# A gated scan of two directions with its schedule of five engines written anew

### What is the reference?

```python
def _gated_scan(gate_f, u_f):
    def step(s, gu):
        g, u = gu
        s = g * s + (1.0 - g) * u
        return (s, s)
    _, ys = lax.scan(step, jnp.zeros_like(u_f[0]), (gate_f, u_f))
    return ys
h = _group_norm(x, gn_w, gn_b)
gate = jax.nn.sigmoid(jnp.einsum('oc,bchw->bohw', gate_w, h) + gate_b[None, :, None, None])
u = jnp.einsum('oc,bchw->bohw', upd_w, h) + upd_b[None, :, None, None]
hw = _gated_scan(gate.transpose(3, 0, 1, 2), u.transpose(3, 0, 1, 2))
hw = hw.transpose(1, 2, 3, 0)
hh = _gated_scan(gate.transpose(2, 0, 1, 3), hw.transpose(2, 0, 1, 3))
hh = hh.transpose(1, 2, 0, 3)
x = x + hh
...
xn = layer_norm(x.transpose(0, 2, 3, 1), norm1_w, norm1_b).transpose(0, 3, 1, 2)
```

### Which lines change?

The scan block gets a new order on every engine. One step of a schedule now touches chunks at fixed distances: DVE drives and scans chunk k and normalises chunk k-2, ACT makes the gates of k+1, PE runs up to two chunks ahead. The order runs on over the ends of the pairs, with the first and last four chunks of a pair written out and a loop over the rest. There are four input buffers instead of two. The folded weights and the biases of all four pairs are made once, ahead of the loop. The drive is written back into the PSUM bank of the update product and scanned from there. The drives and width scans of a chunk come in two halves. The product between the scans comes in two halves on POOL, which also takes over the copy of the carried row. The splitting of the reciprocal deviation into three bf16 parts is written with two casts and two fused operations. In the diff, lines that are taken out are left out: they are those of the function printed above.

```diff
+def reciprocal_parts(dve, k, rstd, high, rest, middle, parts, less, part_step, rstd_done):
+    dve.wait_ge(part_step, k * 4 + 1)
+    dve.tensor_copy(high[:, :], rstd[:, :]).then_inc(part_step, 1)
+    dve.wait_ge(part_step, k * 4 + 2)
+    dve.scalar_tensor_tensor(rest[:, :], high[:, :], less[:, 0:1], rstd[:, :], ALU.mult, ALU.add).then_inc(part_step, 1)
+    dve.wait_ge(part_step, k * 4 + 3)
+    dve.tensor_copy(middle[:, :], rest[:, :]).then_inc(part_step, 1)
+    dve.wait_ge(part_step, k * 4 + 4)
+    dve.scalar_tensor_tensor(parts[:, :], middle[:, :], less[:, 1:2], rest[:, :], ALU.mult, ALU.add).then_inc(rstd_done, 1)
...
+        x_in = [m.sb(f"sc_x{s}", [P, SPAN]) for s in range(4)]
...
         feed = m.sb("sc_feed", [P, S, ROWS + 1])
...
+        high, middle, parts = (m.sb(f"sc_{part}", [P, P], BF16) for part in ("high", "middle", "parts"))
+        part_mask, less = m.sb("sc_part_mask", [P, PARTS]), m.sb("sc_less", [P, 2])
         w_raw = m.sb("sc_w_raw", [P, 2, P])
+        w_fold = [m.sb(f"sc_w_fold{a}", [P, 2, P]) for a in range(n_pairs)]
         b_raw = m.sb("sc_b_raw", [P, 2])
+        bias = [m.sb(f"sc_bias{a}", [P, 2]) for a in range(n_pairs)]
...
+        spread32 = square[:, :].rearrange("p (j q) -> p j q", j=LNJ)
...
+        def schedule(eng, step):
+            def static(first, last):
+                for k in range(first, last):
+                    step(lambda d, k=k: (k + d if 0 <= k + d < N else None, (k + d) % 4,
+                                         min(max(k + d, 0), N - 1) // NCH))
+            static(-2, 0)
+            for a in range(n_pairs):
+                static(a * NCH, a * NCH + 4)
+                with eng.Fori(a * NCH // 4 + 1, (a + 1) * NCH // 4 - 1) as i:
+                    for s in range(4):
+                        step(lambda d, s=s: (i * 4 + (s + d), (s + d) % 4, a))
+                static((a + 1) * NCH - 4, (a + 1) * NCH)
+            static(N, N + 3)
+        def on(chunk, work, *which):
+            k, slot, a = chunk
+            if k is not None:
+                work(k, slot, a, *which)
...
+                with sp.Fori(0, n_pairs) as a:
+                    with sp.Fori(0, NCH // 4) as i:
+                        for s in range(4):
+                            sp.wait_ge(y_done, a * (2 * NCH) + (i * 8 + (2 * s + 2)))
+                            sp.dma_start(x_in[s][:, :], x_v[a, i * 4 + s, :, :]).then_inc(x_loaded[s], 16)
...
+                def gate_block(k, slot, a, b):
+                    if b == 0:
+                        pe.wait_ge(x_loaded[slot], (k // 4) * 16 + 16)
+                    pe.wait_ge(gates_done, k * BLKS + (b + 1))
+                    pe.matmul(ps_gate[b % 2][:, :], w_fold[a][:, 0, :], cols(x_in[slot], b), start=True,
+                              stop=True).then_inc(gate_mm, 1)
+                def update_block(k, slot, a, b):
+                    pe.wait_ge(scanned, k * BLKS + (b + 1))
+                    pe.matmul(ps_upd[b % 2][:, :], w_fold[a][:, 1, :], cols(x_in[slot], b), start=True,
+                              stop=True).then_inc(upd_mm, 1)
+                def centre(k, slot, a, b):
+                    if b == 0:
+                        pe.wait_ge(std_done, k + 1)
+                    if b % 2 == 0:
+                        pe.wait_ge(y_done, k * 2 + (b // 2 + 9))
+                    pe.wait_ge(squared, k * BLKS + (b + 1))
+                    pe.matmul(ps_center[b % 2][:, :], center[:, :], cols(y[slot % 2], b), start=True,
+                              stop=True).then_inc(center_mm, 1)
+                def spread_block(k, slot, a, b):
+                    if b == 0:
+                        pe.wait_ge(rstd_done, k + 2)
+                    pe.wait_ge(normed, k * BLKS + (b + 7))
+                    for j in range(BLK // P):
+                        ins = pe.matmul(ps_spread[b % 2][:, j * P:(j + 1) * P], spread[:, b * (BLK // P) + j, :],
+                                        parts[:, :], start=True, stop=True)
+                    ins.then_inc(spread_mm, 1)
+                def variance(k, slot, a):
                     pe.wait_ge(squared, k * BLKS + (BLKS + 2))
                     pack_variances(pe, ps_var, var_pack, square).then_inc(var_mm, 1)
+                def step(at):
+                    for b in (2, 3):
+                        on(at(0), update_block, b)
+                        on(at(1), gate_block, b)
+                    for b in (0, 2):
+                        on(at(-1), centre, b)
+                        on(at(-1), centre, b + 1)
+                        on(at(-2), spread_block, b)
+                        on(at(-2), spread_block, b + 1)
+                    on(at(-1), variance)
+                    on(at(1), update_block, 0)
+                    on(at(1), update_block, 1)
+                    on(at(2), gate_block, 0)
+                    on(at(2), gate_block, 1)
+                schedule(pe, step)
...
+                def gates(k, slot, a):
+                    s = slot % 2
                     act.wait_ge(down_done, k + 1)
+                    act.wait_ge(fed, k * 2 + 2)
                     for b in range(BLKS):
+                        act.wait_ge(gate_mm, k * BLKS + (b + 1))
                         act.activation(by_row(gate[s])[:, b * per_blk:(b + 1) * per_blk, :], rows(ps_gate[b % 2][:, :]),
+                                       ACT.Sigmoid, bias=bias[a][:, 0:1])
+                        act.activation(cols(keep[s], b), ps_gate[b % 2][:, :], ACT.Sigmoid, bias=neg_bias[a][:, 0:1],
                                        scale=-1.0).then_inc(gates_done, 1)
...
+                def squares(k, slot, a):
+                    act.wait_ge(var_mm, k + 1)
+                    act.wait_ge(normed, k * BLKS + BLKS)
                     for b in range(BLKS):
+                        act.wait_ge(center_mm, k * BLKS + (b + 9))
                         act.activation(cols(square, b), ps_center[b % 2][:, :], ACT.Square)
+                        act.activation(cols(centered[slot % 2], b), ps_center[b % 2][:, :], ACT.Identity,
                                        scale=ln_wb[:, 0:1]).then_inc(squared, 1)
+                    act.wait_ge(y_done, k * 2 + 10)
+                    act.dma_start(y_v[k // NCH, k % NCH, :, :], y[slot % 2][:, :]).then_inc(y_stored[slot % 2], 16)
+                def offset(k, slot, a):
+                    s = slot % 2
+                    act.wait_ge(normed, k * BLKS + (BLKS + 8))
+                    act.activation(xn[s][:, :], xn[s][:, :], ACT.Identity, bias=ln_wb[:, 1:2]).then_inc(xn_done, 1)
+                    act.wait_ge(xn_done, k + 1)
+                    act.dma_start(xn_v[k // NCH, k % NCH, :, :], xn[s][:, :]).then_inc(xn_stored[s], 16)
+                def deviation(k, slot, a):
                     act.wait_ge(var_mm, k + 2)
                     act.wait_ge(rstd_done, k + 1)
                     act.activation(std[:, :], ps_var[:, 0:P], ACT.Sqrt,
                                    bias=eps[:, 0:1]).then_inc(std_done, 1)
+                def step(at):
+                    on(at(1), gates)
+                    on(at(-1), squares)
+                    on(at(-3), offset)
+                    on(at(-1), deviation)
+                schedule(act, step)
...
+                def result(k, slot, a):
+                    s = slot % 2
                     pool.wait_ge(down_done, k + 3)
+                    pool.wait_ge(y_stored[s], k // 2 * 16 + 16)
+                    pool.wait_ge(center_mm, k * BLKS + BLKS)
                     for h in range(2):
                         some = slice(h * (ROWS // 2), (h + 1) * (ROWS // 2))
+                        pool.tensor_tensor(rows(y[s][:, :])[:, some, :], rows(x_in[slot][:, :])[:, some, :],
                                            by_row(down[s])[:, some, :], ALU.add).then_inc(y_done, 1)
+                def feeding(k, slot, a):
+                    s = slot % 2
+                    pool.wait_ge(down_done, k + 2)
+                    if isinstance(k, int) and k % NCH == 0:
+                        pool.memset(feed[:, :, 0], 0.0)
+                    else:
+                        pool.sem_inc(carry_seen, 1)
+                        pool.tensor_copy(feed[:, :, 0], down[1 - s][:, :, ROWS])
+                    if not isinstance(k, int) or k >= 2:
+                        pool.wait_ge(rstd_done, k)
+                    for h in range(2):
+                        some = slice(h * (ROWS // 2), (h + 1) * (ROWS // 2))
+                        pool.wait_ge(scanned, k * BLKS + (2 * h + 4))
+                        pool.tensor_tensor(by_row(feed)[:, some, :], rows(keep[s][:, :])[:, some, :],
+                                           rows(across[:, :])[:, some, :], ALU.mult).then_inc(fed, 1)
+                def step(at):
+                    on(at(-1), result)
+                    on(at(0), feeding)
+                schedule(pool, step)
...
+                def drive(k, slot, a, b):
```

(154 more changed lines are left out.)

108 lines of the change are left out of this document (13 added, 95 removed).

### What did one profiled run look like?

One profiled execution on the slowest core, in us unless ns is written; L12 is line 12 of the kernel. 1 busy time (PEld: TensorE's weight loads), 2 busy tenths in 40 slices (PEclk: granted clock), 3 DMA queues, 4 the chain that ended last, 5 costly groups with the idle time before them and its releaser, 6 DMA issues. The chain is left out here.

```text
span 21541.5 us, 317583 instructions
## 1 busy us (share of the span) xinstructions
PE 17783.7 (83%) x107478; PEld 12894.1 (60%) x107478; DVE 16367.2 (76%) x14109; ACT 11883.1 (55%) x14268; POOL 9600.1 (45%) x8076
## 2 busy tenths in 40 slices
PE   1766666888888788888888888888888889999998
PEld 0333334777777666666666666666666679983333
DVE  7999996444444899999999999999999952224444
ACT  0666665555555555555555555555555532237776
POOL 0444442111111566666666666666666620002222
PEclk9888888999999888998998989998889989999999
DMA  7333333333333111111111111111111135544444
GB/s 265 135 131 130 134 129 106 79 79 79 79 79 77 34 30 31 29 30 30 29 30 31 29 29 31 29 31 30 29 29 32 29 88 150 151 155 185 182 181 171
DMA packets 986304, 1796.33 MB, mean 83 GB/s; under 512 B 47889, under 2 KB 837009, under 8 KB 878674
## 3 DMA queue, kind: packets, MB, share of 16 engines
q1 hardware_dynamic: 528722, 1109.94, 17.0%
q10 hardware_dynamic: 456704, 674.29, 10.5%
HBM read 970.85 MB, written 813.21 MB: 83 GB/s over the span
## 5 line engine op out<-in xcount | busy, mean ns | idle before, releaser
L990 PE MATMUL df_ps_logit<-df_hidden,df_filter_w 65*128 (+1 forms) x28800 | 4845.9, 326 | 931.9 <-ACT df_terms L1037 795.9
L990 PEld LDWEIGHTS df_ps_logit<-df_hidden,df_filter_w 65*128 65x128 f32 x28800 | 4403.9, 200 | 1423.5 <-issue 1419.9
L1164 DVE TENSOR_REDUCE df_sums<-df_terms 128x1512 f32 (+1 forms) x1600 | 4832.4, 3020 | 0.0
L1037 ACT ACTIVATE df_terms<-df_ps_logit 128x1512 f32<-128x1512 f32 x1600 | 2289.3, 1431 | 3970.3 <-PE df_ps_logit L1000 3956.9
L1100 POOL TENSOR_TENSOR df_partial<-df_products 128x672 f32<-128x672 f32 x1600 | 2592.4, 1620 | 2779.2 <-DVE df_products L1160 2779.2
L1160 DVE TENSOR_TENSOR df_products<-df_terms,df_ps_window 128x1512 f32<-128x1512 f32 x1600 | 2754.2, 1721 | 132.0 <-ACT df_ps_window L1043 90.5
L981 PE MATMUL df_ps_conv<-df_plane,df_conv_w 128*64 128x168 f32 x28800 | 2797.4, 346 | 59.9 <-DMA df_plane<-polar_scratch 55.8
L1146 DVE TENSOR_REDUCE df_largest<-df_ps_logit 128x168 bf16<-128x1512 f32 x1600 | 2759.4, 1725 | 72.8 <-PE df_ps_logit L990 67.5
L981 PEld LDWEIGHTS df_ps_conv<-df_plane,df_conv_w 128*64 128x64 f32 x28800 | 2170.1, 155 | 998.2 <-issue 887.3
L806 DVE COPY fs_mirrored<-fs_by_col 128x256 f32<-128x256 f32 x1024 | 719.1, 748 | 2040.7 <-ACT fs_by_col L718 2039.9
L1434 POOL TENSOR_TENSOR ff_x<-ff_y,ff_x 128x512 f32<-128x512 f32 x512 | 645.0, 1270 | 3375.3 <-DMA ff_x<-image_scratch 1840.3
(11 more groups left out here) (174 smaller groups left out, 30596.7 us busy)
## 6 DMA issues: line engine op xcount, KB each, us to landing
df_plane<-polar_scratch SPq DMA_DIRECT2D x320, 486.0 KB, 6.1
filtered_scratch<-df_turned SPq DMA_DIRECT2D x320, 420.0 KB, 4.5
st_x<-in_x SPq DMA_DIRECT2D x64, 2048.0 KB, 7.6
sc_x<-in_x SPq DMA_DIRECT2D x128, 1024.0 KB, 4.9
y_scratch<-sc_y ACTq DMA_DIRECT2D x128, 1024.0 KB, 3.9
xn_scratch<-sc_xn ACTq DMA_DIRECT2D x128, 1024.0 KB, 3.9
fs_x<-xn_scratch SPq DMA_DIRECT2D x256, 512.0 KB, 4.6
image_scratch<-is_image ACTq DMA_DIRECT2D x256, 512.0 KB, 3.6
```

The costliest lines, as they stand in the source:

```text
L990: ins = pe.matmul(ps_logit[t][:, tap // 3, tap % 3 * TILE:tap % 3 * TILE + TILE], filter_w[:, tap, :], hidden[:, bass.ds(n % 2 * CHUNK + a ...
L1037: act.activation(terms[t][:, :, :].rearrange("p (b c) q -> p b (c q)", b=3), logits(t), ACT.Exp).then_inc(exped, 1)
L1164: dve.tensor_reduce(sums[:, 0, bass.ds(n % 2 * CHUNK + at(it, t), TILE)], w[:, :, :].rearrange("p k q -> p q k"), AX.X, ALU.add).then_inc( ...
```

### How long did it take before?

| stretch (us from the start) | PE | PEld | DVE | ACT | POOL | granted PE clock |
|---|---|---|---|---|---|---|
| whole span, 21541.5 | 17783.7 | 12894.1 | 16367.2 | 11883.1 | 9600.1 | |
| 2000 to 3000, within the scan | 680.4 | 305.3 | 943.2 | 647.0 | 429.8 | 0.84 |
| 1200 to 1300, one pair ends, the next starts | 62.1 | 27.7 | 71.7 | 52.3 | 34.4 | 0.76 |
| 1300 to 1400, within the scan | 70.3 | 31.3 | 98.5 | 69.0 | 43.0 | 0.86 |

### What did the forecast say?

The scan block was taken as bound by DVE, 23.3 us a chunk. Going to 18.8 us saves 576 us over 128 chunks, the seams some 55 us: 21555 - 630 = 20925 us, range 20770 to 21150.

### Faster or slower?

Change in run time: -2.5%.

The changed kernel takes 21034.1 us (median of four runs, 21026.8 to 21044.9) against 21557.5 us before (four runs): a ratio of 0.9754, 95% interval 0.9737 to 0.9771, 523 us less. The span of the profiled execution fell from 21541.5 to 21043.1 us, by 498 us; the traces account for these 498 us, and the other 25 us lie in the differences from one execution to the next (before: 21543.3 us with the profile, 21553.9 to 21593.8 without).

The account below looks back on a forecast made before the run.

Parts of the forecast that it names:

- DVE's work in a chunk: Scan block: without the copy, the subtraction's 2.4 us, the cast's 1.0 us and smaller operations, DVE has some 16.8 us of 23.3.
- a fused operation, which I expect not to wait for POOL: Splitting of the reciprocal on DVE: the fused operation replacing the 2.76 us subtraction at L195 wouldn't stand until POOL's operation ends.
- POOL's product is kept back until the split is done: Scan block: the change makes POOL's product, 4.56 us before, start only after DVE's split is over.
- The 2.4 us taken off for the subtraction: Splitting on DVE: part of the 23.3 us chunk expected to go when the subtraction becomes a fused operation.
- The waits of a chunk: Scan block: third and fourth drive wait for PE, last spreading blocks behind ACT's squares; 2 us, making the period 18.8 us.
- The passages between pairs: Three seams between pairs in the scan block, one costing DVE about 27 us, give back some 55 us more.
- A ring of waits through PE, ACT and DVE longer than 23.3 us: Rival from PE's fixed order between two updates: at 24 us a chunk the kernel takes 21590 us; chance of slower 0.04.

### Why was the prediction right, and where a step of it was wrong?

The forecast was 20925 us, 20770 to 21150. Measured were 21034.1 us, 523 us less than before instead of 630.

**The main cause.** DVE no longer stands behind POOL. In a chunk outside the passages between pairs DVE was busy for 22.8 to 22.9 of 23.2 or 23.3 us; now it is busy for 16.7 us, and the mean chunk takes 19.89 us: some 6.2 us less of busy time, against 2.8 us more of waiting. Most of the 6.2 us was standing still. Timeline of DVE before, first beside POOL's sum (3015.86 to 3021.53 us) and product (3028.90 to 3033.46 us), then the same operations in the passage between two pairs, where POOL is idle or, at the copy, starts only 0.16 us after it:

```profile
3017.59 1.22 DVE L193 CAST sc_high<-sc_rstd 128x128 bf16<-128x128 f32 x1
3018.84 2.85 DVE L195 TENSOR_TENSOR sc_rstd<-sc_rstd,sc_high 128x128 f32<-128x128 f32 x1
...
3031.18 2.54 DVE L514 COPY sc_feed<-sc_down 128x256 f32<-128x256 f32 x1
...
1217.79 0.23 DVE L193 CAST sc_high<-sc_rstd 128x128 bf16<-128x128 f32 x1
1218.05 0.29 DVE L195 TENSOR_TENSOR sc_rstd<-sc_rstd,sc_high 128x128 f32<-128x128 f32 x1
...
1241.96 0.37 DVE L514 COPY sc_feed<-sc_down 128x256 f32<-128x256 f32 x1
```

On average the subtraction of 128 columns took 2.76 us, the carry copy 2.35 us and the cast 1.17 us. Now the operations that DVE runs beside POOL's are of kinds that keep their time there (drives and scans that read the drive from PSUM, the reciprocal), and the splitting of the reciprocal deviation comes where POOL is idle. Two runs show that it is the order and the place of the data, not the form of the operations. With the old splitting and the copy on DVE put back into the new order the kernel took 21154.6 us, and the subtraction and the copy took 0.29 and 0.49 us; with the new operations alone in the old order it took 21474.0 us, and the fused one took 2.77 us. The order in turn needs the drive in PSUM: with the drive back in SBUF the kernel took 21391.3 us, so 357 of the 523 us depend on it, since the mean of the width scans, which run beside POOL's sum and product, went from 659 to 1417 ns. It also needs the halves of the product: in one piece the kernel is some 300 us slower. These parts carry each other and don't add up.

The Trainium skill says the same in "SBUF — State Buffer", section "Who interferes with whom": a DVE instruction with two SBUF inputs contends with a GpSimd instruction that reads SBUF, and one with at most one SBUF input, outside the 2-port modes, doesn't. The traces agree in both halves, 6.37 against 2.36 us for four width scans beside POOL's sum. By the same section copies and casts can contend too; the trace agrees, 2.35 us for the copy while POOL runs and 0.37 us in the first chunk of a pair, where it starts ahead of POOL's product.

**DVE's work in a chunk: right.** It was put at 16.8 us once the copy, the long subtraction and most of the cast were gone. The measured busy time is 836 of 1000 us, in a chunk of 19.89 us 16.6 us.

**"a fused operation, which I expect not to wait for POOL": wrong, without harm to the sum.** In the old order the fused operation took 2.77 us, as long as the subtraction: it too reads two tiles in SBUF. It is short in the changed kernel, 0.35 us, because the split now comes when POOL's sum is over. The forecast also said that POOL's product is kept back until the split is done, and that held: it starts at 2014.97 us in the chunk shown, behind the split's last operation. The 2.4 us taken off for the subtraction thus came about, but by the order and not by the form.

**The waits of a chunk: right in kind, too small.** The third and fourth drive were to wait for PE, and the last spreading products behind ACT's squares, 2 us together. They wait 2.5 and 0.65 us, 3.2 us. The missing 1.2 us, about 150 us in 128 chunks, is the step that failed; smaller errors the other way took back about a third of it. The cause is PE's clock: in most chunks PE ran at half speed for 3.4 us where a drive waits for it, after a pause of 3.7 us. With eight products whose results nobody reads in that pause the clock stayed full, the two waits fell to 1.1 and 0.6 us, the period was 18.42 us and the kernel took 20840.7 us, 193 us less. The forecast named PE's 16 us of busy time but gave the half speed no term, although PE's granted clock in the scan before was 0.84. There the half speed cost next to nothing: between one chunk and another outside the passages the granted clock varied from 0.74 to 0.90, and all of these chunks took 23.2 or 23.3 us. One such stretch, from about 3016.6 to 3019.9 us, lay under the cast and the subtraction that stood behind POOL, and the third drive behind them didn't wait. With DVE's work shorter such stretches came onto the path.

The Trainium skill tells of such swings in "TensorE: Matmul & The Clock Gate", section "HAM oscillation — how this bites in real kernels", where PE waits for a DMA in every turn of a loop and each turn starts at the low clock. The trace agrees for 104 chunks of the changed kernel (granted clock 0.92 or 0.84); in 21 more, of 18.4 us, the clock was 1.00 throughout, and in 20 of these the pause was the same 3.71 us.

**The passages between pairs: a little too small.** Three passages were to give back 55 us together. Each cost 23 us more than two plain chunks, 69 us in all by the starts of the height scans, and nothing is left of them after. No run tells apart how much of this the order running on and the weights folded ahead of the loop are each worth. The first height scan also starts 10 us earlier, which the forecast left out.

**A ring of waits through PE, ACT and DVE longer than 23.3 us, the way to a slower kernel: did not come.** The longest interval is 21.00 us.

### What carries over to other kernels?

Where DVE is the limit and POOL works beside it, lay the two timelines over each other before counting operations: a small DVE operation that ends just when POOL's does is a wait. In this kernel it went away by moving the operation, not by writing it in another form; and the scans kept their time beside POOL because one of their inputs came from PSUM. When the bottleneck's work shrinks, look again at what it hid: pauses and half-speed stretches of PE that cost next to nothing before come onto the path, and cheap useless products in a pause may pay.

### What did the runs show of the hardware?

Width scans along 256 elements, by the place of their second input (the first is in SBUF) and by what POOL does: from SBUF with POOL idle, eight took 4.77 us, 0.60 us each; from PSUM with POOL idle, four took 2.41 us; from PSUM beside POOL's sum, four took 2.36 us; from SBUF beside POOL's sum, four took 6.37 us. In the chunk looked at, the half-speed stretch after a pause of 3.7 us began 1.4 us after PE had work again (clock 0.95 in those 1.4 us, 0.52 in the 3.4 us behind them). And extra PE work made the kernel 193 us faster: PE's granted clock over 500 us rose from 0.92 to 1.00.
